# Two attentions of an eight-core kernel: heads placed in pairs, late keys and values in other steps, projection in the tail

### Which function is being tuned?

```python
def _L0_xattn_ref(x, cross_input, ...):     # cross_input: 4 x 1601 x 128
    q = _heads(x @ Wq + bq)                 # 16 heads of 16
    k = _heads(x @ Wk + bk)
    v = _heads(x @ Wv + bv)
    att = jnp.einsum('bhqd,bhkd->bhqk', q, k) * scale
    att = jnp.where(causal[None, None], att, -jnp.inf)
    y = jnp.einsum('bhqk,bhkd->bhqd', jax.nn.softmax(att, axis=-1), v)
    qc = _heads(x @ Wcq + bcq)
    kc = _heads(cross_input @ Wck + bck)
    vc = _heads(cross_input @ Wcv + bcv)
    attc = jnp.einsum('bhqd,bhkd->bhqk', qc, kc) * scale
    y = y + jnp.einsum('bhqk,bhkd->bhqd', jax.nn.softmax(attc, axis=-1), vc)
    return y.transpose(0, 2, 1, 3).reshape(x.shape[0], T, C) @ Wp + bp

x = x + L0_xattn(layernorm(x), ctx_512)     # "first"
x = x + L0_ffn(layernorm(x))                # "local"
x = x + L1_xattn(layernorm(x), ctx_512)     # "last": only attention to the context
x = x + L1_ffn(layernorm(x))                # "moe"
```

### Which lines change?

- A placing job handles two heads (h and h + 2): each of its three terms is two products of 32 rows into two neighbouring banks, and ScalarE copies both in one instruction. The fill ring has two slots of two banks instead of three of one, and the lead before the first look of the late attention is two jobs of two heads instead of four of one.
- The fills of the opening stand after every second look, over its first 22 looks, rather than after every look to its end; the wait for the last of them moves from step 0 to the end of the opening, and each look of a causal group waits for the placing of its heads. The warming product of the late opening stands before the looks of group 0.
- The late keys and values are made in steps 53 to 66 instead of 6 to 58.
- The projection of the finished groups moves from the last four steps into the tail: one part behind the last weighing, one behind the sums' turn, two behind the spread.
- The store of the inverted sums gets its own step in SyncE's queue.

```diff
@@ -53,11 +53,12 @@
 OWN_BANKS = [0, 1, 2, 3]
 DEN_BANK, SPREAD_BANKS = 5, [4, 6, 7, 5]
 LAG = 2
+LAST_LOOK = 53
 PROBS = 11
 LEAD_SCORES = 3
 WEIGH_HALF = T // 2
 SPLIT_RING, PREP_RING = 4, 7
-SUMS, FILL_BANKS = 2, [4, 5, 6]
+SUMS, FILL_BANKS = 2, [4, 6]
 WARM_UP, TILL_NEXT = 12, 14
 TAIL_HALF = T // 2
 KEY_CHUNK = 401
@@ -667,7 +668,7 @@
         split = Splitter(nc, ph, ph, max(u[3] for u in units), "beside")
         split.units = units
     for it in attentions:
-        fills += [(("place", it, c, kind, hh), "act") for c in range(CT) for hh in range(H // CT) for kind in "qk" if kind in it.placed]
+        fills += [(("place", it, c, kind, hh), "act") for c in range(CT) for hh in (0, 1, 4, 5) for kind in "qk" if kind in it.placed]
     for n in range(NGR):
         at_step[first_step[n] - 1].append((("mx", n), "act"))
 
@@ -683,10 +684,13 @@
     assert [j for j in order if j[0][0] == "mx"] == [(("mx", n), "act") for n in range(NGR)]
     jobs = Jobs(ph, order, RING_BANKS, ps, f"{name}_ring")
     fill = Jobs(ph, fills, FILL_BANKS, ps, f"{name}_fill")
-    lead = fills[0:HG] if groups[0][0].placed else []
+    lead = fills[0:HG // 2] if groups[0][0].placed else []
     opening, more_fills = list(lead), fills[len(lead):]
+    spots = (through[0] - 4) // 2
     for i, entry in enumerate(through_ring(-1)):
-        opening += [entry] + more_fills[len(more_fills) * i // len(through_ring(-1)):len(more_fills) * (i + 1) // len(through_ring(-1))]
+        opening.append(entry)
+        if i % 2 and i // 2 < spots:
+            opening += more_fills[len(more_fills) * (i // 2) // spots:len(more_fills) * (i // 2 + 1) // spots]
 
     odd_copied = ph.sem("odd_copied")
 
@@ -710,6 +714,10 @@
 
         return min(first_step[n + 1] + LAG - 1, STEPS)
 
+    def invert_step(n):
+
+        return first_step[n + 1] + (4 if groups[n + 1][0].KT > NT else 5)
+
     def first_query(n, kt):
         it = groups[n][0]
         return it.ktiles[kt][0] if it.causal else 0
@@ -723,6 +731,9 @@
                 for h in range(HG):
                     sp.dma_start(den[32 * h:32 * h + 32, :], sums_of[n % SUMS][32 * h + D:32 * h + D + 1, :]
                                  .rearrange("p (a b) -> p a b", b=HG * T // P)).then_inc(den_in, 16)
+
+            def spread_sums(n):
+
                 sp.wait_ge(inverted, n + 1)
                 sp.dma_start(den_spill[n].rearrange("h (a b) -> (h a) b", b=HG * T // P), den[:]).then_inc(den_out, 16)
                 sp.wait_ge(den_out, 16 * (n + 1))
@@ -766,6 +777,8 @@
                 for n in range(NGR):
                     if sums_step(n) == s and n < NGR - 1:
                         turn_sums(n)
+                    if n < NGR - 1 and s == invert_step(n):
+                        spread_sums(n)
             for u in range(max(0, len(units) - SPLIT_RING), len(units)):
                 sp.wait_ge(*split.spilled_by(u))
 
@@ -839,8 +852,8 @@
                 elif job[0] == "place":
                     _, it, c, kind, hh = job
                     dst, bias = (it.qpack, 0.0) if kind == "q" else (it.kpack, store["ones_at"][0:ROWS, hh % 2:hh % 2 + 1])
-                    nc.scalar.activation(dst[0:ROWS, 8 * c + hh, 0:T], bank[0:ROWS, 0:T], ACT.Copy if kind == "q" else ACT.Identity,
-                                         bias=bias).then_inc(mine.taken["act"], 1)
+                    nc.scalar.activation(dst[0:ROWS, 8 * c + hh:8 * c + hh + 3:2, 0:T], fill.two_banks(job)[0:ROWS, :, 0:T],
+                                         ACT.Copy if kind == "q" else ACT.Identity, bias=bias).then_inc(mine.taken["act"], 1)
                 else:
                     copy_largest(lambda out, src: nc.scalar.activation(out, src, ACT.Copy), job[1], 0).then_inc(jobs.taken["act"], 1)
 
@@ -923,7 +936,7 @@
                 for job in look_at[s]:
                     largest(job)
                 for n in range(NGR - 1):
-                    if s == first_step[n + 1] + (4 if groups[n + 1][0].KT > NT else 5):
+                    if s == invert_step(n):
                         invert(n)
                 for job, who in at_step[s]:
                     if who == "dve":
@@ -965,10 +978,12 @@
                 for kind in "qk":
                     if kind not in it.placed and g in (0, NG // 2) and (first, qt, ch) == (0, 0, 0):
                         pe.wait_ge(it.packed[kind, g // 2, LEAD], PACKED[LEAD])
-                    elif kind in it.placed and not it.causal and (qt, ch) == (0, 0):
+                    elif kind in it.placed and (qt, ch) == (0, 0):
                         for h in (g * HG + first, g * HG + first + 1):
-                            pe.wait_ge(*fill.taken_at(("place", it, h // 8, kind, h % 8)))
+                            pe.wait_ge(*fill.taken_at(("place", it, h // 8, kind, h % 8 - (h % 4 & 2))))
                 ring_free(pe, job)
+                if n == 0 and it.placed:
+                    keep_warm(nc, jobs.two_banks(job)[:, 0, :], k, 1)
                 for t, to in tiles:
                     for odd in range(2):
                         h, rows = g * HG + first + odd, slice(64 * odd, 64 * odd + LEADING * D)
@@ -994,9 +1009,6 @@
                     pe.wait_ge(*jobs.taken_at(("mx", n)))
                 if kt == 0 and m == 1:
                     pe.wait_ge(odd_copied, n + 1)
-                if i == 0:
-                    for job, _ in fills[-len(FILL_BANKS):]:
-                        pe.wait_ge(*fill.taken_at(job))
                 if i >= S2_RING:
                     pe.wait_ge(exp_done, i - S2_RING + 1)
                 out = ps[0:rows, SCORE_BANK + i % S2_RING, :]
@@ -1044,8 +1056,10 @@
                     _, it, c, kind, hh = job
                     parts = setup["parts_of"](it, kind, c)
                     for part in range(3):
-                        ins = nc.tensor.matmul(bank[0:ROWS, 0:T], store["into"][kind][part][:, hh, :], parts[:, part, 0:T],
-                                               start=(part == 0), stop=(part == 2))
+                        for other in range(2):
+                            block = slice(D * (hh - hh % 2 + 2 * other), D * (hh - hh % 2 + 2 * other + 2))
+                            ins = nc.tensor.matmul(fill.two_banks(job)[0:ROWS, other, 0:T], store["into"][kind][part][block, hh + 2 * other, :],
+                                                   parts[block, part, 0:T], start=(part == 0), stop=(part == 2))
                 elif job[0] == "mx":
                     pe.wait_ge(max_split, 5 * (job[1] + 1))
                     for qt in range(NT):
@@ -1065,8 +1079,8 @@
 
             for job, _ in opening:
                 make(job)
-                if groups[0][0].placed and job[0] == "look":
-                    keep_warm(nc, ps[:, AV_BANK, :], k, 1)
+            for job, _ in fills[-len(FILL_BANKS):]:
+                pe.wait_ge(*fill.taken_at(job))
             for i in range(NT):
                 ins = nc.tensor.matmul(ps[:, AV_BANK, i * P:(i + 1) * P], k["sum_rows"][:], k["onesb"][:],
                                        start=True, stop=True)
@@ -1092,16 +1106,16 @@
                         weigh(s - LAG, WEIGH_HALF, T)
                 for job in between[len(early):]:
                     make(job)
-                if s >= STEPS - NT:
-                    project(s - (STEPS - NT))
             for s in range(STEPS - LAG, STEPS):
                 weigh(s)
+            project(0)
             for t in range(NT):
                 if t % (TAIL_HALF // P) == 0:
                     pe.wait_ge(last_sums, t // (TAIL_HALF // P) + 1)
                 ins = nc.tensor.matmul(ps[:, DEN_BANK, t * HG:(t + 1) * HG], sums[:, t * P:(t + 1) * P],
                                        k["spread"][:, 0:P:32], start=True, stop=True)
             ins.then_inc(den_mm, 1)
+            project(1)
             pe.wait_ge(den_inv, 1)
             for t in range(NT):
                 for h in range(HG):
@@ -1109,6 +1123,8 @@
                                            den_by_q[:, t, h:h + 1].to_broadcast([P, 32]), k["ident"][:],
                                            start=True, stop=True, skip_group_check=True)
                 ins.then_inc(spread_mm, 1)
+            project(2)
+            project(3)
             for t in range(NT):
                 pe.wait_ge(y_last, t + 1)
                 nc.tensor.matmul(ps[:, OWN_BANKS[t], 0:C], y[:, NG - 1, t * P:(t + 1) * P], wo[:, NG - 1, :],
@@ -1238,7 +1254,7 @@
             {"attention": cross, "weights": cross_kv, "loaded": (cross_in, 16 * len(cross_loads)), "halves": [1],
              "values_first": False, "steps": None},
             {"attention": LateShape(late), "weights": late_kv, "loaded": (late_in, 16 * len(late_loads)), "halves": [0, 1],
-             "values_first": False, "steps": (NT + 2, NG * (selfs.KT + cross.KT) - 6)}])
+             "values_first": False, "steps": (LAST_LOOK, NG * (selfs.KT + cross.KT) - 1)}])
         ph.clear()
```

### What did one profiled run look like?

The page is one execution under the profiler, slowest core; times in us unless marked ns, Lnnn a source line. Parts: engine busy times, 40 slices in busy tenths (PEclk is TensorE's granted clock), DMA queues, the critical chain, the costliest instruction groups (busy, mean ns, idle before and its releaser), DMA issues. The chain is left out here.

```text
span 872.5 us, 16427 instructions; the slowest of 8 cores (864.0 to 872.5 us)
## 1 busy us (share of the span) xinstructions
PE 781.7 (90%) x4899; PEld 377.7 (43%) x4899; DVE 471.6 (54%) x797; ACT 459.8 (53%) x998; POOL 165.0 (19%) x233
## 2 busy tenths in 40 slices
PE   5879999999988888898998999988799998998998
PEld 2434323223233344456665555643222222254898
DVE  3258777875771035865356454337988886015221
ACT  4436776777667623444446145233368887941221
POOL 5430211321303003321040230120100101103200
PEclk9979999999999999999999999999999999997999
DMA  6998401111003108200000000059200256007000
GB/s 149 133 185 118 53 16 29 55 30 29 13 2 82 55 8 254 73 1 1 1 2 1 2 1 2 1 93 168 33 1 2 15 194 207 14 2 198 21 2 13
DMA packets 55025, 49.21 MB, mean 56 GB/s; under 512 B 22313, under 2 KB 46014, under 8 KB 54942
## 3 DMA queue, kind: packets, MB, share of 16 engines
q1 hardware_dynamic: 54942, 48.16, 25.4%
HBM read 40.48 MB, written 6.05 MB: 53 GB/s over the span
## 5 line engine op out<-in xcount | busy, mean ns | idle before, releaser
L896 DVE TENSOR_REDUCE first_mx<-first_ps 128x2 f32<-128x1024 f32 (+4 forms) x136 | 144.2, 1096 | 53.2 <-PE first_ps L975 34.7
L867 ACT ACTIVATE first_prob<-first_ps 128x512 f32<-128x512 f32 (+4 forms) x272 | 135.4, 564 | 41.9 <-PE first_ps L1003 31.8
L896 DVE TENSOR_REDUCE last_mx<-last_ps 128x2 f32<-128x1024 f32 (+1 forms) x104 | 117.1, 1179 | 20.8 <-PE last_ps L975 20.0
L867 ACT ACTIVATE last_prob<-last_ps 128x512 f32<-128x512 f32 (+1 forms) x208 | 111.9, 598 | 27.1 <-PE last_ps L1003 26.2
L1003 PE MATMUL last_ps<-last_late_qpack,last_late_kpack 112*128 112x512 bf16 (+1 forms) x208 | 65.9, 388 | 3.5 <-ACT last_prob L867 2.2
L1003 PE MATMUL first_ps<-first_cross_qpack,first_cross_kpack 112*128 112x512 bf16 (+1 forms) x208 | 65.2, 387 | 2.8 <-ACT first_prob L867 1.3
L1018 PE MATMUL last_ps<-last_prob,all_late_vals 128*17 128x512 f32 (+3 forms) x536 | 58.3, 507 | 0.8 <-ACT last_work L851 0.8
L1018 PE MATMUL first_ps<-first_prob,first_cross_vals 128*17 128x512 f32 (+2 forms) x496 | 57.2, 533 | 0.7 <-ACT first_work L851 0.6
L975 PE MATMUL first_ps<-first_cross_kpack,first_cross_qpack 48*128 48x512 bf16 (+1 forms) x256 | 37.6, 340 | 11.6 <-DMA first_cross_qpack<-cross_qspill 7.0
L1003 PEld LDWEIGHTS last_ps<-last_late_qpack,last_late_kpack 112*128 112x128 bf16 (+1 forms) x208 | 16.9, 98 | 69.4 <-issue 67.2
L1961 PE MATMUL local_ps<-local_hnT,local_w 128*128 128x256 f32 (+1 forms) x192 | 44.6, 382 | 1.7 <-DVE local_hnT L1793 1.1
(11 more groups left out here) (337 smaller groups left out, 1276.4 us busy)
## 6 DMA issues: line engine op xcount, KB each, us to landing
tail_w<-in_L_ffn_W SPq DMA_DIRECT2D x8, 1024.0 KB, 13.0
first_cross_kpack<-cross_kspill SPq DMA_DIRECT2D x24, 200.1 KB, 6.7
last_late_kpack<-late_kspill SPq DMA_DIRECT2D x24, 200.1 KB, 7.1
moe_w<-in_L_ffn_W SPq DMA_DIRECT2D x8, 512.0 KB, 8.2
local_w<-in_L_ffn_w SPq DMA_DIRECT2D x2, 1364.0 KB
late_kspill<-first_beside_parts SPq DMA_DIRECT2D x6, 300.8 KB, 4.1
first_work<-first_den_spill SPq DMA_DIRECT2D x28, 64.0 KB, 2.1
first_cross_qpack<-cross_qspill SPq DMA_DIRECT2D x24, 64.0 KB, 5.5
```

What stands on the lines that cost most here:

```text
L867: nc.scalar.activation(prob[0:rows, i % PROBS, q0:T], ps[0:rows, SCORE_BANK + i % S2_RING, q0:T], ACT.Exp, scale=SCALE).then_inc(exp_done, 1)
L896: nc.vector.tensor_reduce(out, src, AX_X, ALU.max).then_inc(jobs.taken["dve"], 1)
```

### What were the times without the change?

| | |
|---|---|
| measured time, median of 3 | 879.61 us (878.72 to 899.13) |
| profiled execution | 874.28 us, span of the slowest core 872.5 us |
| spans of the cores | 864.0 to 872.5 us |
| busy in the span | PE 781.7 us (90%), VectorE 471.6 (54%), ScalarE 459.8 (53%), GpSimd 165.0 (19%) |
| looks on VectorE | 144.2 us in the first attention, 117.1 us in the late one |
| exponentials on ScalarE | 135.4 us and 111.9 us |
| placing products | 96 in the first attention (64.7 to 95.4 us), 48 in the late one (591.1 to 628.7 us) |

### Faster or slower?

The edit cost 1.7% of the run time.

The changed kernel took 891.97 us, the median of 4 executions; the kernel before took 883.38 us on the same chips. These medians include executions in a slower state of the chip, so the ratios in this document are taken from the fast executions alone: here 1.017, with a 95% interval of 1.013 to 1.022. The change made the kernel slower. The profiled execution took 889.71 us. The loss shows in the mean granted clock of every core: 0.92 to 0.93, where it was 0.97 to 0.98.

What follows compares the result with a forecast made beforehand. Bounds assumed: TensorE, then VectorE in the first opening, VectorE in the late attention, ScalarE in steps taking late keys. Gains 6 + 1.5 + 3 + 4 + 1.5 = 16 us gave 864 us, 854 to 874 in 8 of 10 cases.

Steps and rivals of the forecast that it cites:

- 32-row products overlap and cost 0.14 us each: First opening: paired 32-row products overlap like 48-row ones, so 96 placing products cost about 14 us instead of 25.3.
- TensorE saves 11 us in the first opening: First opening: TensorE saves 11 us of some 40, but VectorE's looks limit next, so 6 us are gained.
- only the shorter lead counts: Late attention's opening: VectorE already limits, so smaller placing products gain nothing; the shorter lead gains 1.5 us.
- Late keys and values 3 us: First attention's steps: moving these jobs saves 14 us, but the later steps bounded by ScalarE take 11 back; net 3.
- projection in the steps and its wait 7 us: Last four steps: projection costs about 5 us in each attention, plus 2.3 us waiting for GpSimd in the first.
- 3.5 us come back in each tail: Both tails: gaps are short, so most of the moved projection lies on the path, costing 3.5 us in each.
- The late steps were to give 5 us: Late attention's last four steps: without projection about 5 us less; net 1.5 us after the tail's cost.
- The rival named: Opening: no overlap, 12 us more; crowded last steps 3.8 instead of 3.1 us, 10 more; 886 us, no separate chance given.

### Why was the prediction wrong?

The forecast was 864 us, 16 us less than before; the kernel became about 15 us slower, 1.017 of before.

The loss is in the two openings, which grew by 15.7 us together, and its main cause is TensorE's clock in the late one, with the order of the placing in the first. The openings are the stretches ahead of each attention's steps in which TensorE makes the first looks and the placing products. With both openings left as they were and the other parts of the change kept, the kernel took 0.992 of before instead of 1.017.

- The late opening grew from 34.5 to 44.8 us, and the cause is TensorE's clock: it was granted 1.00 there before the change and 0.50 after it, all the way. With two full warming products ahead of each look the clock was back at 1.00 and the opening took 38.1 us, 6.7 less.
- The first opening grew from 46.1 to 51.5 us, and there the order of the work decides: the placing now stands in bursts behind every second look instead of one piece behind each look. With only that order put back the opening took 45.1 us, although the clock still fell. The fall, to 0.50 for 30 to 40 us from 65 or 70 us on, took away the gain that the smaller products were to bring.

What brings the clock down was tested with the rows of the placing products, 32 of TensorE's 128. With one head to a placing job, everything else equal and only the rows changed from 128 to 32, the late opening went from 36.9 to 52.0 us, the first from 56.0 to 73.0, and the kernel from 1.011 to 1.047 of before. But the 32 rows are not the whole loss: with 128-row products in the changed kernel, and nothing else put back, the openings took 52.0 and 41.0 us and the kernel 1.015 of before, no better within the noise.

Point by point:

- "32-row products overlap and cost 0.14 us each." Right, at full clock: six took 0.85 us in pairs, where six of 128 rows take 1.47. The Trainium skill, TensorEngine Tiling (Array Packing), Key Properties, says that different tiles can execute in parallel; the trace agrees. The step that failed is the next one: all placing and all looks were priced at full clock, and that the clock would stay was taken for granted. The 96 placing products of the first opening took 19.3 us instead of 14. With one head to a job and 32 rows the clock was 0.50 with TensorE busy 44.00 of 44 us in the first opening; before the change it was 1.00 in the late opening with TensorE busy 28.58 of 35 us. So here a full TensorE was not enough for the full clock, and a less busy one kept it. The Trainium skill, TensorE: Matmul & The Clock Gate, Part 1, says that the clock is set by how busy the engine has been; taken as the busy share of the profile, this case's rows disagree, and the measurement decides.
- "TensorE saves 11 us in the first opening, VectorE's looks limit next, so 6 us are gained." Two things failed. The order was not priced: two or three fills behind every second look leave VectorE without a look, and the last looks stand alone. With 128-row products, so at full clock until about 90 us, the packed pairs took 52.0 us and the pairs spread after every look 47.7, against 46.1 before. And the clock fell: spread and with 32 rows VectorE ran 13 looks without a gap, as forecast, until the clock dropped, and the opening took 45.1 us. The forecast gain of 6 us was seen in no run.
- "In the late attention only the shorter lead counts, 1.5 us gained." Wrong by 12 us in the opening. TensorE had seemed to have slack there, about 8.5 of 10 us busy beside a full VectorE, but its placing and warming work also held the clock. At 0.50 the two products of a look take 0.61 us instead of 0.39 and six placing products 1.53 instead of 0.85, and VectorE falls from 9.89 of 10 us busy to 6.96. Two causes are shown: the 32 rows (above), and the pairs, which make half as many jobs of twice the size. With 128 rows, one head to a job took 36.9 us and pairs 41.0. That the longer stretches of looks without placing are what brings the clock down between pairs is read from the trace, where it fell in such a stretch, and not tested by itself. Nor did the lead shrink: the first look came 20.6 us into the phase instead of 19.1, since it now waits for two copies of two heads (1.92 us together).
- "Late keys and values 3 us, projection in the steps and its wait 7 us, together 10 us less in the first attention's steps." The sum was nearly right: 9.0 us less with only these parts changed (215.4 to 206.4). Its two terms were not timed apart, and the first rests on a doubtful reading: the steps that now take the late keys were called bound by ScalarE, 12.48 of 14 us busy, but TensorE was busy 14.00 of 14 in the same row. In the changed kernel 6.0 us were left; its steps began at the low clock of the opening on every core, and with 128-row pairs spread after every look, where the clock was 1.00 at that point, they took 207.1 us instead of 209.4.
- "3.5 us come back in each tail." Too high: 2.3 and 1.6 us came back. That more of the projection fitted into the waits than was counted is likely, but was not tested. The late steps were to give 5 us and gave 2.1. The run with the old openings shows where the rest went: its three cores with the clock at 0.99 to 1.00 throughout took 146.3 to 147.6 us, where before such cores took 150.7 to 152.1, but the clock of the other five averaged 0.94 and they took 152.6 to 152.9. The gain was there, and the clock took it again.
- The rival named was that the products would not overlap and the crowded last steps would grow. They did overlap, and the steps got shorter; that the time came out on this rival's side is no merit of its mechanism, since the price came through the clock and the order.

What stays open: what else in the late opening differs from before (36.9 us with one head and 128 rows, 34.5 before) was not taken apart; nor was the ring of two slots instead of three tried by itself; and the late keys and the projection were not timed apart from each other, since before the change the projection waits for the ring's last jobs, which would not yet be made.

### What carries over to other kernels?

Where a profile shows TensorE with slack beside a full VectorE, ask what holds its clock before making its work smaller: here products of 32 rows instead of 128, which in pairs took a bit over half the time, made the looks beside them 1.6 times as long. Read the granted clock by stretch, and on every core, not the busy share. If the small products are wanted, full-array warming products between them can buy the clock back where TensorE has room for them, as in the late opening here, and not where it is already full, as in the first. And when filler work is moved ahead, look at what its consumer has in store: in the first opening bursts of two or three pieces behind two looks cost about what the packing was to save. In the late opening spreading the same pieces made it longer, so the order has to be measured in each place.

### What did the runs show of the hardware?

- The granted clock stayed at 0.50 through stretches of 44.00 of 44 us and 18.00 of 18 us busy. In the second, products of 32 rows took 8.9 us, of 48 rows 5.9 and warming products of 128 rows 5.5, partly at the same time. The same sequence with placing products of 128 rows ran at 1.00, busy 8.82 and 9.11 of 10 us.
- A clock of 1.00 was kept with less: 28.58 of 35 us busy in the late opening before the change.
- The order of 32-row products did not matter for their overlap: three of one head followed by three of the other took 0.86 us, alternating ones 0.85. Three and three for heads in the same 32 rows took 1.47.
- ScalarE's copy of two heads, 112 x 1024, took 1.02 us against 0.60 for one of 112 x 512, so pairing the copies saved 0.18 us a pair.
